# A graph network's sorting rounds and first gathers: one-hots in lines of eight, four columns instead of five, two buffers, sixteen gathers inside the degrees

## The diff under test

- First round: the column of an edge inside its group is narrowed to 4 candidates (`NEAR`), not 5; a rounded linear term ("drift") is added to the rank, and the first candidate column is computed from `t + 8`. The moving operand has 3 x 16 x 4 = 192 columns, not 240.
- The one-hots and value tables of the moving operand are laid out with eight neighbouring classes next to each other (`[.., column of edges, 8]`), so a matmul reads runs of eight float16 numbers; before, neighbouring classes lay 28 numbers apart. The values are first spread eightfold (`val8`).
- Row one-hots have two buffers in both rounds, and PSUM three in the first. The order of VectorE's work in the first round is new.
- The overflow edges' attention, the zero and one fills, the first six quads' loads and the first four quads' gathers (16 of 464) are issued inside `degrees`. The wait for the stores of 1/sqrt(deg) moves from the end of `degrees` to the end of `attention`.

```diff
-GROUPS, BLOCKS, GROUP_COLS, NEAR = 16, 29, 26, 5
+GROUPS, BLOCKS, GROUP_COLS, NEAR, LINE = 16, 29, 26, 4, 8
 WINDOWS = ((0, 47), (21, 84), (48, 108), (76, 108))
+AHEAD, GATHERED = 6, 4
...
+    SPARE = NB * NPB - e.N
...
-        return min(max(t // 16 - NEAR // 2, 0), CG - NEAR)
+        return min(max((t + 8) // 16 - NEAR // 2, 0), CG - NEAR)
...
+                ch.done(dve.tensor_scalar(t1[0:1, :], e.iota16[0:1, 0:ET], SPARE * float(P) / e.N, ROUND, ALU.mult, ALU.add))
+                ch.done(dve.tensor_scalar(drift16[:, :], t1[0:1, :], -ROUND, None, ALU.add))
...
+                    if g == G - 1:
+                        pe.matmul(pR[g % 4][:, 0:ET], e.ones16[0:1, :], drift16[:, :], start=False, stop=False, skip_group_check=True)
...
-            hot_r = c1.enter_context(nc.sbuf_tensor("src_hot_r", [P, P, HALF], F16))
-            hot_w = c1.enter_context(nc.sbuf_tensor("src_hot_w", [P, NW, HALF], F16))
-            moved = [c1.enter_context(nc.sbuf_tensor(f"src_moved{i}", [P, PARTS, NW, CH], F16)) for i in range(2)]
-            pM = [c1.enter_context(nc.psum_tensor(f"src_pM{i}", [P, 512], F32)) for i in range(2)]
+            WL = NW // LINE
+            hot_r = [c1.enter_context(nc.sbuf_tensor(f"src_hot_r{i}", [P, P, HALF], F16)) for i in range(2)]
+            hot_w = c1.enter_context(nc.sbuf_tensor("src_hot_w", [P, WL, HALF, LINE], F16))
+            near8 = c1.enter_context(nc.sbuf_tensor("src_near8", [P, HALF, LINE], F16))
+            val8 = [c1.enter_context(nc.sbuf_tensor(f"src_val8_{i}", [P, PARTS, CH, LINE], F16)) for i in range(2)]
+            values = [c1.enter_context(nc.sbuf_tensor(f"src_values{i}", [P, PARTS * WL, CH, LINE], F16)) for i in range(2)]
+            pM = [c1.enter_context(nc.psum_tensor(f"src_pM{i}", [P, 512], F32)) for i in range(3)]
...
                 def rows_hot(h):
-                    if h:
-                        dve.wait_ge(s_move, PER * h)
                     for r in range(P):
-                        dve.tensor_scalar(hot_r[:, r, :], row16[:, h * HALF:(h + 1) * HALF], float(r), None, ALU.is_equal).then_inc(s_row, 1)
+                        dve.tensor_scalar(hot_r[h][:, r, :], row16[:, h * HALF:(h + 1) * HALF], float(r), None, ALU.is_equal).then_inc(s_row, 1)
 
                 def near_hot(h):
                     if h:
                         dve.wait_ge(s_val, PER * h)
-                    for w in range(NW):
-                        dve.tensor_scalar(hot_w[:, w, :], near16[:, h * HALF:(h + 1) * HALF], float(w), None, ALU.is_equal).then_inc(s_near, 1)
-
-                def values(k):
+                        dve.wait_ge(s_near, WL * h)
+
+                    dve.tensor_tensor(near8[:, :, :], near16[:, h * HALF:(h + 1) * HALF].unsqueeze(2).to_broadcast([P, HALF, LINE]),
+                                      e.iota16[:, 0:LINE].unsqueeze(1).to_broadcast([P, HALF, LINE]), ALU.subtract).then_inc(s_near8, 1)
+                    dve.wait_ge(s_near8, h + 1)
+                    for m in range(WL):
+                        dve.tensor_scalar(hot_w[:, m, :, :], near8[:, :, :], float(LINE * m), None, ALU.is_equal).then_inc(s_near, 1)
+                    dve.wait_ge(s_near, WL * (h + 1))
+
+                def product(k):
+                    if k >= 2:
+                        dve.wait_ge(s_val, k - 1)
+                    dve.tensor_copy(val8[k % 2][:, :, :, :], val16[:, :, k * CH:(k + 1) * CH].unsqueeze(3).to_broadcast([P, PARTS, CH, LINE]))                       .then_inc(s_val8, 1)
                     if k >= 2:
                         dve.wait_ge(s_move, k - 1)
+                    dve.wait_ge(s_val8, k + 1)
                     at = (k % PER) * CH
                     for part in range(PARTS):
-                        m = dve.tensor_tensor(moved[k % 2][:, part, :, :], hot_w[:, :, at:at + CH],
-                                              val16[:, part, k * CH:(k + 1) * CH].unsqueeze(1).to_broadcast([P, NW, CH]), ALU.mult)
+                        m = dve.tensor_tensor(values[k % 2][:, part * WL:(part + 1) * WL, :, :].rearrange("p m t i -> p m (t i)"),
+                                              hot_w[:, :, at:at + CH, :].rearrange("p m t i -> p m (t i)"),
+                                              val8[k % 2][:, part, :, :].rearrange("p t i -> p (t i)").unsqueeze(1).to_broadcast([P, WL, CH * LINE]),
+                                              ALU.mult)
                     m.then_inc(s_val, 1)
 
                 def put(k):
@@ -299,20 +322,19 @@
                     if k:
                         dve.wait_ge(s_put, k)
                     dve.tensor_tensor(places[:, :, c0:c1_], places[:, :, c0:c1_],
-                                      pM[k % 2][:, 0:PARTS * G * (c1_ - c0)].rearrange("p (g c) -> p g c", c=c1_ - c0), ALU.add).then_inc(s_put, 1)
-
-                for h in range(2):
-                    if h:
-                        near_hot(h)
-                        rows_hot(h)
-                    else:
-                        rows_hot(h)
-                        near_hot(h)
-                    dve.wait_ge(s_near, NW * (h + 1))
-                    for k in range(PER * h, PER * (h + 1)):
-                        values(k)
-                        if k:
-                            put(k - 1)
+                                      pM[k % 3][:, 0:PARTS * G * (c1_ - c0)].rearrange("p (g c) -> p g c", c=c1_ - c0), ALU.add).then_inc(s_put, 1)
+
+                near_hot(0)
+                product(0)
+                rows_hot(0)
+                product(1)
+                rows_hot(1)
+                for k in range(2, CHUNKS):
+                    if k == PER:
+                        near_hot(1)
+                    product(k)
+                    put(k - 2)
+                put(CHUNKS - 2)
...
-                    to = pM[k % 2][:, 0:PARTS * G * (c1_ - c0)]
-                    if k >= 2:
-                        pe.wait_ge(s_put, k - 1)
+                    to = pM[k % 3][:, 0:PARTS * G * (c1_ - c0)]
+                    if k >= 3:
+                        pe.wait_ge(s_put, k - 2)
                     pe.matmul(to, e.zeros16[:, 0:P], e.zeros16[:, 0:PARTS * G * (c1_ - c0)], start=True, stop=False, skip_group_check=True)
                     pe.wait_ge(s_row, P * (h + 1))
                     pe.wait_ge(s_val, k + 1)
                     for t in range(k * CH, (k + 1) * CH):
                         o = column0(t) - c0
-                        m = pe.matmul(to.rearrange("p (g c) -> p g c", c=c1_ - c0)[:, :, o:o + NEAR], hot_r[:, :, t - h * HALF],
-                                      moved[k % 2][:, :, :, t - k * CH].rearrange("p a w -> p (a w)"), start=False, stop=t == (k + 1) * CH - 1,
+                        m = pe.matmul(to.rearrange("p (g c) -> p g c", c=c1_ - c0)[:, :, o:o + NEAR], hot_r[h][:, :, t - h * HALF],
+                                      values[k % 2][:, :, t - k * CH, :], start=False, stop=t == (k + 1) * CH - 1,
                                       skip_group_check=True)
                     m.then_inc(s_move, 1)
...
-                hot_r = c1.enter_context(nc.sbuf_tensor("src_hot_s", [P, P, HALF2], F16))
+                hot_r = [c1.enter_context(nc.sbuf_tensor(f"src_hot_s{i}", [P, P, HALF2], F16)) for i in range(2)]
                 moved = [c1.enter_context(nc.sbuf_tensor(f"src_slotted{i}", [P, NV, CH2], F16)) for i in range(2)]
-                low = c1.enter_context(nc.sbuf_tensor("src_low_part", [P, NB], F32))
-                value = c1.enter_context(nc.sbuf_tensor("src_value", [P, NB + 1], F32))
+                low, value = e.oth, e.lo
...
-                            if h:
-                                dve.wait_ge(s_tab, 2)
                             for r in range(P):
-                                dve.tensor_scalar(hot_r[:, r, :], rank16[:, h * HALF2:(h + 1) * HALF2], float(r), None, ALU.is_equal)\
+                                dve.tensor_scalar(hot_r[h][:, r, :], rank16[:, h * HALF2:(h + 1) * HALF2], float(r), None, ALU.is_equal)\
...
-                    ch.done(dve.tensor_copy(e.oth_i[:, :], e.oth[:, :]))
+                    ch.done(dve.tensor_scalar(e.oth_i[:, :], e.oth[:, :], 0.0, float(e.N - 1), ALU.max, ALU.min))
...
             pool.memset(zeros[:, :], 0.0).then_inc(s_zero, 1)
+            pool.wait_ge(so_idx, 1)
+            pool.indirect_dma_start(ov_rows[:, 0, :], None, e.x[:, :],
+                                    bass.IndirectOffsetOnAxis(ap=ov_idx[:, 0:1], axis=0)).then_inc(so_rows, 16)
+            pool.indirect_dma_start(ov_rows[:, 1, :], None, e.x[:, :],
+                                    bass.IndirectOffsetOnAxis(ap=e.oth_i[:, NB:NB + 1], axis=0)).then_inc(so_rows, 16)
+
+            for s in range(AHEAD):
+                pool.memset(e.ahead.own[s][:, :, :], 0.0).then_inc(s_plain, 1)
+            for s in range(AHEAD):
+                pool.memset(e.ahead.x1r[s][:, :, D + 1:D + 3], 1.0).then_inc(s_plain, 1)
```

(153 more changed lines are left out.)

78 lines of the change are left out of this document (7 added, 71 removed).

## The program it belongs to

```python
q = (x[src] @ qW).reshape(e, 4, 24); k = (x[dst] @ kW).reshape(e, 4, 24); v = (x[dst] @ vW).reshape(e, 4, 24)
exp_s = exp(clip(einsum('ehd,ehd->eh', q, k), -10.0, 10.0))
norms = segment_sum(exp_s, src, n)[src]
res = segment_sum((exp_s / (norms + 1e-08))[:, :, None] * v, src, n).reshape(n, 96)
x = layernorm(x + (x + res))

deg = segment_sum(1, concat(dst, range(n)), n); dinv = rsqrt(deg)
agg = segment_sum((x @ W_gcn)[src2] * (dinv[src2] * dinv[dst2])[:, None], dst2, n) + b_gcn   # src2, dst2 with the loops
y = agg + x @ W_lin + b_lin
out = layernorm(x + (x + y * tanh(softplus(y))))
```

## Where the time went without the edit

| what | value |
|---|---|
| kernel, median of 3 runs | 1734.41 us |
| the profiled execution, its own time / its span | 1736.21 us / 1734.5 us |
| busy, whole span: PE, DVE, ACT, POOL | 1383.9, 1378.6, 982.0, 922.6 us |
| first round's moving, from the first row one-hot to the last chunk put down | 63.4 to 278.0 us |
| in the stretch 88 to 164 us: PE busy, DVE busy, granted clock | 71.56 us, 29.35 us, 0.50 |
| second round's moving, VectorE's first one-hot to its first use of the result | 317.0 to 411.6 us, granted clock 0.50 |
| degrees, VectorE's first to last instruction | 417.4 to 455.2 us |
| attention's gathers on POOL, first to last | 477.9 to 1081.5 us; 464 of them, mean 996 ns |
| in the stretch 600 to 700 us: PE busy, DVE busy, granted clock | 98.25 us, 93.39 us, 1.00 |
| in 500 to 1080 us: PE's wait for the gathered rows | 13.2 us in 45 waits |
| convolution's first gather on POOL | 1110.95 us |

### One profiled run, no edit

How to read it: one execution, slowest core, us unless ns; L and a number is a source line. 1 busy time by engine, 2 the same in 40 slices (tenths; PEclk the granted TensorE clock), 3 DMA queues, 4 the chain that set the end, 5 groups by cost and what they waited for, 6 DMA issues and landing times. The chain is left out here.

```text
span 1734.5 us, 41401 instructions
## 1 busy us (share of the span) xinstructions
PE 1383.9 (80%) x10402; PEld 1150.7 (66%) x10402; DVE 1378.6 (79%) x5526; ACT 982.0 (57%) x2708; POOL 922.6 (53%) x962
## 2 busy tenths in 40 slices
PE   2389599356479999999999999388888888888883
PEld 2133136255368888888888888377777777777773
DVE  5844634854259999999999999589999999999996
ACT  0000000000237888888888887468787878787785
POOL 2000000000077777777777777277777777777771
PEclk9655556555789999999999999799999999999997
DMA  0000000000034544444544545345555555555552
GB/s 24 3 3 2 0 0 2 7 2 3 9 88 122 126 124 124 126 123 124 126 124 123 126 122 122 93 96 142 134 144 137 142 139 141 138 140 145 136 143 64
DMA packets 115108, 160.14 MB, mean 92 GB/s; under 512 B 25570, under 2 KB 99880, under 8 KB 114994
## 3 DMA queue, kind: packets, MB, share of 16 engines
q1 hardware_dynamic: 85068, 111.89, 22.1%
q0 software_dynamic: 29760, 46.72, 14.7%
q10 hardware_dynamic: 198, 0.60, 0.1%
HBM read 119.60 MB, written 39.92 MB: 92 GB/s over the span
## 5 line engine op out<-in xcount | busy, mean ns | idle before, releaser
L1096 POOL DMA_INDIRECT a_dst_rows<-in_x,src_oth_i x464 | 462.2, 996 | 150.1 <-issue 150.1
L1377 POOL DMA_INDIRECT c_rows<-x_rows,edge_src x464 | 449.2, 968 | 170.8 <-issue 170.8
L804 POOL MEMSET deg_zeros<- 128x432 f16 x1 | 0.5, 457 | 385.6 <-POOLq L440 385.6
L332 PE MATMUL src_pM<-src_moved,src_hot_r 128*128 128x240 f16 x392 | 165.0, 593 | 47.9 <-DVE src_moved L292 47.9
L1530 PE MATMUL c_bank<-ident,c_own_s 108*96 108x108 f32 x928 | 112.4, 265 | 102.4 <-DVE c_hot L1456 56.5
L1533 PE MATMUL c_bank<-c_hot,c_rows 128*96 128x128 f32 (+3 forms) x928 | 181.2, 338 | 0.0
L1147 ACT ACTIVATE a_x1r<-a_hid,a_shift,a_rstd 108x96 f32<-108x96 f32 x464 | 177.3, 455 | 0.1
L1530 PEld LDWEIGHTS c_bank<-ident,c_own_s 108*96 108x96 f32 x928 | 94.6, 165 | 123.5 <-issue 123.5
L1456 DVE TENSOR_SCALAR c_hot<-quad_rows,edge_rel,c_rows 128x188 f32<-128x188 f32 x464 | 150.8, 387 | 30.2 <-DMA c_rows<-x_rows,edge_src 21.7
L1269 PE MATMUL a_pKV<-kv_w,a_dstT 96*128 96x192 f32 x928 | 171.5, 328 | 0.0
L1545 PE MATMUL c_bank<-lin_w,c_ownT 100*108 100x96 f32 x928 | 163.8, 258 | 0.0
(11 more groups left out here) (297 smaller groups left out, 3256.3 us busy)
## 6 DMA issues: line engine op xcount, KB each, us to landing
x_rows<-a_x1r SPq DMA_DIRECT2D x115, 168.8 KB
c_own<-x_rows SPq DMA_DIRECT2D x115, 168.8 KB
c_dinvr<-dinv_rows SPq DMA_DIRECT2D x116, 162.0 KB
a_own<-in_x SPq DMA_DIRECT2D x115, 162.0 KB
out<-c_res SPq DMA_DIRECT2D x115, 162.0 KB
a_lo_b<-lo_rows SPq DMA_DIRECT2D x116, 108.0 KB
a_dst_rows<-in_x,src_oth_i POOLq DMA_INDIRECT x464
c_rows<-x_rows,edge_src POOLq DMA_INDIRECT x464
```

What stands on the lines that cost most here:

```text
L332: m = pe.matmul(to.rearrange("p (g c) -> p g c", c=c1_ - c0)[:, :, o:o + NEAR], hot_r[:, :, t - h * HALF], moved[k % 2][:, :, :, t - k * C ...
L1096: pool.indirect_dma_start(dst_rows[s][:, j, :], None, e.x[:, :], bass.IndirectOffsetOnAxis(ap=e.oth_i[:, b:b + 1], axis=0)).then_inc(d_row ...
L1377: pool.indirect_dma_start(rows[s][:, j, :], None, e.x1_rows[:, :], bass.IndirectOffsetOnAxis(ap=e.edge_src[:, b:b + 1], axis=0)).then_inc( ...
```

## On the chip

Change in run time: -9.6%.

The changed kernel takes 1566.7 us (median of 4 runs, 1562.64 to 1570.77), the kernel before 1733.79 us (median of 4): ratio 0.9037, 95% interval 0.9001 to 0.9073. The profiled executions spanned 1569.0 and 1734.5 us, a difference of 165.5 us.

| stretch | before, us | after, us | difference |
|---|---|---|---|
| up to the first round's moving | 63.4 | 64.3 | +0.8 |
| first round's moving | 214.6 | 105.8 | -108.8 |
| second round's ranking | 38.9 | 39.4 | +0.5 |
| second round's moving, to the first use of its result | 94.7 | 75.0 | -19.7 |
| from there to the end of the degrees (the flag is written) | 43.5 | 44.6 | +1.1 |

The account below looks back on a forecast made before the run. The prediction took TensorE to pace the first round still, and summed three consecutive stretches: 1734.4 - 99 (first round) - 19 (second round) - 31 (attention) + 1 (added work) is 1586 us. It predicted 1588 us, range 1562 to 1640.

Parts of the forecast that it names:

- The scattered read is what held TensorE: First round's moving: the scattered moving operand causes TensorE's 1.75 ns a column, against 0.80 for packed rows at clock 0.50.
- slow PSUM writes in short runs: First round's rival: short strided PSUM writes keep 1.75 ns a column, chunk 9.5 us, kernel about 1638 us; no chance given.
- A product in runs of eight at about 175 ns at half clock: First round's moving: a product of 192 columns in runs of eight should cost about 175 ns at clock 0.50.
- TensorE sets the pace at 5.2 us a chunk, for -99 us: First round's moving: TensorE, at 5.2 us a chunk with zeroing, still paces; 115 us instead of 214.6, minus 99.
- Chunks 0 and 1 hidden under the second set of one-hots: First round's moving: both row one-hots (31 us) stand ahead, with chunks 0 and 1 inside the second's 15.5 us.
- The second round's second buffer, -19 us: Second round: row one-hots are made during the vector engine's 24.3 us wait; TensorE's 19.5 us gap goes, minus 19.
- Attention, -31 us, cut from 35 because TensorE was 98% busy: Attention: 14 us overflow work plus 16 gathers at 1.30 us move under the degrees' counting; 35, counted as minus 31.
- Added work, about 1 us: On the path: drift and clamps add about 1 us.
- Slower by the general path: Four columns miss an edge, the general path replaces both layers: about 2200 us if half slower; slower overall 0.03.

## Afterwards

### Why the prediction was right in size, and where it was not

The forecast was 1588 us in a range of 1562 to 1640; the kernel takes 1566.7 us, 21 us below the forecast and near the lower end. The main cause of the gain is the first round's moving stage, 108.8 of 165.5 us in the traces, and in it the layout of TensorE's moving operand. Put into the kernel before by itself, runs of eight neighbours took it from 1736.3 to 1638.6 us; taken out of the changed kernel by themselves, they cost 54 us (1621.1 against 1566.7 us). At the same half clock a product of 192 columns takes 168 to 202 ns with runs of eight and 339 ns with neighbours 56 bytes apart.

Step by step:

- **The scattered read is what held TensorE.** The forecast took it from two rates at half clock, 1.75 ns a column in this stage and 0.80 ns for packed columns elsewhere, and kept slow PSUM writes in short runs as the rival. Right: the changed kernel with the old layout alone, and the same writes, takes 339 ns. With the old layout and the stationary operand packed it is 336 ns, so it is the moving read. The 0.80 ns was read from a stretch (41.9 to 43.0 us) that the forecast puts at half clock, while the profile's granted clock for it reads 1.00; from 46.65 us on the same 1372 columns pass in 0.59 us, 0.43 ns a column. What confirms a rate near 0.80 at half clock is the changed kernel itself: 168 ns for 192 columns, 0.87 ns a column, at a granted 0.50. The Trainium skill, page "Advanced Engine Details and Errata", section "SBUF Cachelines", says that SBUF has lines of 16 bytes and that accesses which go to another line each time pay a penalty. The runs of eight, 16 bytes each, agree with it: 168 to 202 ns against 339. Taken as one fixed penalty it would make 56 and 96 bytes alike; measured are 339 and 486 ns, and the measurement decides.
- **A product in runs of eight at about 175 ns at half clock.** Too low for most chunks, and the writes in short runs, which the forecast set aside as the rival, have a part in it. Once the read is packed, they show: at half clock the one chunk of the changed kernel that writes side by side takes 168 ns a product, those with gaps between their runs of four about 202 ns; at full clock, in a kernel with five candidate columns, it is 110 against 141 ns. VectorE was at work beside the 168 and the 202 ns alike. These are chunks at different places of the stage; no kernel was built that changes the writes alone, so this cause is read and not shown. With the read scattered they do not show (343 ns side by side, 339 ns with gaps).
- **TensorE sets the pace at 5.2 us a chunk, for -99 us.** This step failed: the forecast carried the clock of 0.50 over from the trace of before. In the new layout the clock was 1.00 for 11 of the 14 chunks (0.93 on average from 118 to 170 us), a product takes 112 ns there, TensorE needs 3.1 us, and VectorE paces the stage with 4.3 us of its own work. 12 chunks at 0.9 us less are 10.8 us, and the stage took 105.8 us where the forecast had 115: -108.8 and not -99. At half clock a chunk with gaps took 5.6 us, so the 5.2 us was too high for the clock that came and too low for the one assumed.
- **Chunks 0 and 1 hidden under the second set of one-hots.** They are hidden, and it gives nothing. With one buffer for the row one-hots the kernel took 1563.6 us (1566.7 with two, no difference beyond the intervals) and the stage 105.6 us against 105.8, as VectorE has to make the one-hots in either case and does not wait for TensorE there. What narrowing from five columns to four gives comes through VectorE as well: with one buffer and five columns the stage took 117.3 us, TensorE waiting about 1 us in nearly every chunk.
- **The second round's second buffer, -19 us.** Right: -19.7 us. VectorE's wait of 24.3 us is gone from the timeline, and TensorE's gap with it. There TensorE is the slower engine. This was read from the two traces; it was not undone alone.
- **Attention, -31 us, cut from 35 because TensorE was 98% busy.** The mechanism held, the cut did not, and the term was sized too small: -41.0 us. 16.3 us came at the start, where the forecast had 14, and 27.6 us with 16 gathers fewer on GpSimd's queue, which issues one per 1.29 us, where it had 21; 2.9 us were given back at the end. Without the gathers inside the degrees the kernel took 1590.2 us, and TensorE's wait for gathered rows grew from 5.8 to 28.2 us. A busy share of 98% did not mean that TensorE paced attention. The count explains 20.8 of the 27.6 us, 16 x 1.30; the other 6.8 are a pitch of 1.286 and not 1.301 us. That goes with the gathers ahead: in the three kernels that leave all 464 to attention the pitch was 1.297 to 1.301 us, in the six with 448 it was 1.282 to 1.293. Why stays open.
- **Added work, about 1 us.** The traces show 0.8 us ahead of the stage, 0.5 in the second round's ranking and 1.1 up to the end of the degrees, 2.4 in all, and 1.6 us in the convolution, which the change leaves alone.
- **Slower by the general path:** it did not run. Attention's and the convolution's gathers, which only the fast path has, are all there.

Two errors of 10 us in the same direction, the first round's and attention's, are most of the 21 us; the work added gave back 3. Of the rest 2 us are the forecast's own (its sum is 1586 and it says 1588), and 2 lie between the profiled executions and the medians. The first took TensorE for slower than it then was. In attention the cut for a busy TensorE is 4 of the 10, the start 2 and the closer pitch 7, less the 3 given back at the end. That the total fell inside the range says little for the first round's step, which had the wrong engine as the pace.

### What to carry to other kernels

Before TensorE's time is taken for its columns, look at the distance between neighbours in the moving operand. Here runs of eight float16 took a product from 339 to about 202 ns at the same half clock, and to 112 ns with the full clock that came with them; the freed time is only worth what the next engine allows: after it VectorE set the pace, and its work (tables, one-hots) was the only thing left that paid. A second buffer pays only where the engine that fills it is the one that waits: it went with 20 us in the second round, where TensorE had waited for the one-hots, and gave nothing in the first.

### What the runs showed that was not expected

- The granted clock goes with the layout. With neighbours 56 bytes apart TensorE was busy for 114.2 of 116 us and the clock stayed at 0.50 (1.2 GHz); in runs of eight it was busy for 37.7 of 51.7 us at 0.93. Products that took TensorE longer because their operand was scattered kept it busy and did not bring the full clock. The second round's products, still scattered, ran at 0.50 in both kernels, busy for 16.0 of 16.0 us.
- Doubling the clock made a product of 192 columns in runs of eight, written with gaps, 1.8 times faster, from about 202 to 112 ns. At full clock the products with gaps take 0.58 ns a column with 192 columns and 0.59 with 240; the one chunk of 240 columns written side by side takes 0.46, near the 0.43 of packed columns. So the writes seem to hold most of the rest.
- The cost grew with the distance from 56 to 96 bytes (339 to 486 ns); these are two distances, with one execution of the second. But the degrees' counting products read 32 to 63 moving columns 928 bytes apart, 348 of them in 9.13 us, 26 ns each at clock 1.00, 0.51 ns a column on average. They load only four stationary columns. Why they are not slow stays open.
- VectorE wrote 196 float16 numbers 256 bytes apart in 492 ns, packed in 121 ns.
